# Transposing the second image into the convolution's banks, moving the attention-times-v products one step later, and residual corners on 32x32 tiles

## What was changed

Four things change. The transposes of the second image's exponentials go to the convolution's two banks (1 and 2) and no longer wait until the first image's copies have left banks 5 and 6; the first scores of the next unit wait for the first image's copies only, the convolution's first tap for the second image's. The products with v (`attn3_v`) and their copy (`copy_w`) are done one step later, after the next unit's first scores and the column sums. The last unit's column sums and products stand before the residual. In the residual the two off-diagonal 128x128 blocks, in which the band reaches only a corner, are replaced by one 32x32 corner each, still of 512 columns.

```diff
@@ -305,6 +305,7 @@
         ps_x, ps_t, ps_q = bank[0], bank[3], bank[4]
         ps_c = [bank[1], bank[2]]
         ring = [bank[5], bank[6]]
+        turned = [bank[5], bank[6], bank[1], bank[2]]
         W_COLS = 2 * PAIRS * VS
         CS_COL, GM_COL, GV_COL = W_COLS, W_COLS + 8, W_COLS + 10
         ps_w = bank[7]
@@ -489,6 +490,8 @@
                     if tap == 0:
                         since(eng, s_pad, u)
                         since(eng, s_cvt, u, 1)
+                        for k in range(2, 4):
+                            since(eng, s_e3t[k], u, 3)
                         eng.nop(nofuse=True)
                     dy, dx = divmod(tap, KS)
                     for half, img in ((0, 0), (1, 1), (0, 1), (1, 0)):
@@ -546,7 +549,7 @@
                         since(eng, s_kd, u)
                     for b in range(2):
                         if n == 0:
-                            since(eng, s_e3t[2 + b], u, 1)
+                            since(eng, s_e3t[b], u, 1)
                         else:
                             nth(eng, s_exp, u, PAIRS, b)
                     for img in range(2):
@@ -561,19 +564,14 @@
                     nth(eng, s_exp, u, PAIRS, PAIRS - 1)
                     for tile in range(2):
                         k = 2 * img + tile
-                        if k >= 2:
-                            since(eng, s_e3t[k - 2], u)
+                        if k == 2:
+                            since(eng, s_cvt, min(u + 2, NU - 1) if isinstance(u, int) else u + 2)
                         for p in range(PAIRS):
-                            ins = eng.transpose(ring[tile][:, p * P:(p + 1) * P],
+                            ins = eng.transpose(turned[k][:, p * P:(p + 1) * P],
                                                 e3[:, img, p, tile * P:(tile + 1) * P], ident[:, :])
                         ins.then_inc(s_tr, 1)
 
                 def attn3_v(u, par):
-                    since(eng, s_vd, u)
-                    since(eng, s_wd, u, 1)
-                    since(eng, s_csd, u, 1)
-                    front = u + FRONT
-                    since(eng, s_gve, min(front, NU - 1) if isinstance(u, int) else front)
                     for k in range(4):
                         since(eng, s_e3t[k], u)
                     for img in range(2):
@@ -589,7 +587,9 @@
 
                 def column_sums(u, par):
                     since(eng, s_a, u)
-                    since(eng, s_wd, u)
+                    since(eng, s_wd, u, 1)
+                    front = u + FRONT
+                    since(eng, s_gve, min(front, NU - 1) if isinstance(u, int) else front)
                     for n in range(PAIRS):
                         for j in range(P // CT):
                             ins = eng.matmul(ps_w[j * CT:(j + 1) * CT, CS_COL + 2 * n:CS_COL + 2 * n + 2],
@@ -609,6 +609,7 @@
                         sim(u, par, 0)
                     if sums:
                         column_sums(u - 1, 1 - par)
+                        attn3_v(u - 1, 1 - par)
                     if front:
                         x_by_channel(u + FRONT, 1 - par)
                     taps_of(0, 5)
@@ -634,16 +635,22 @@
                         conv_by_token(u + 2, par)
                     if back:
                         attn3_by_token(u, 1)
-                        attn3_v(u, par)
 
                 def residual(h):
 
                     for a in range(2):
                         if h >= 2:
                             eng.wait_ge(s_resd[a], h - 1)
-                        for b in range(2):
-                            ins = eng.matmul(res_bank(h, a)[:, :], toep[:, h, b, a * P:(a + 1) * P],
-                                             v_by_image[:, :, b, h * D:(h + 1) * D], start=(b == 0), stop=(b == 1))
+                        eng.matmul(res_bank(h, a)[:, :], toep[:, h, a, a * P:(a + 1) * P],
+                                   v_by_image[:, :, a, h * D:(h + 1) * D], start=True, stop=False,
+                                   skip_group_check=True)
+
+                    low, high = slice(0, CT), slice(P - CT, P)
+                    for a, rows, cols in ((0, low, high), (1, high, low)):
+                        ins = eng.matmul(res_bank(h, a)[cols, :],
+                                         toep[rows, h, 1 - a, a * P + cols.start:a * P + cols.stop],
+                                         v_by_image[rows, :, 1 - a, h * D:(h + 1) * D], start=False, stop=True,
+                                         skip_group_check=True)
                         ins.then_inc(s_res, 1)
 
                 def scale():
@@ -658,10 +665,10 @@
                 eng.wait_ge(s_toep, 16 * HEADS)
                 for par in range(2):
                     eng.wait_ge(s_vst[par], 16 * NU // 2)
+                column_sums(NU - 1, (NU - 1) % 2)
+                attn3_v(NU - 1, (NU - 1) % 2)
                 for h in range(HEADS):
                     residual(h)
-                    if h == 1:
-                        column_sums(NU - 1, (NU - 1) % 2)
                     if h == 5:
                         scale()
 
@@ -773,7 +780,6 @@
 
                 def copy_w(u):
                     by_pair = ps_w[:, 0:W_COLS].rearrange("p (n c) -> p n c", c=VS)
-                    since(eng, s_wr, u)
                     eng.reciprocal(rr3[:, :].rearrange("p (n o) -> p n o", o=1), by_pair[:, :, 2 * D:VS]).then_inc(s_r3, 1)
                     since(eng, s_r3, u)
                     for hh in range(2):
@@ -785,7 +791,7 @@
                     ins.then_inc(s_wd, 1)
 
                 def keep_column_sums(u):
-                    since(eng, s_cs, u)
+                    since(eng, s_wr, u)
                     eng.tensor_copy(cs_all[:, bass.ds(u, 1), :].rearrange("p u (n i) -> p (u n) i", i=2),
                                     ps_w[:, CS_COL:CS_COL + 8].rearrange("p (n c) -> p n c", c=2))\
                        .then_inc(s_csd, 1)
@@ -796,6 +802,7 @@
                             maxima(u, 0, b)
                     if sums:
                         keep_column_sums(u - 1)
+                        copy_w(u - 1)
                     if front:
                         channel_moments(u + FRONT)
                     if proj:
@@ -820,8 +827,6 @@
                         landmark_k(u + 1, 1 - par)
                     if conv_:
                         add_t(u + 2, par)
-                    if back:
-                        copy_w(u)
 
                 def copy_residual(h):
                     eng.wait_ge(s_res, 2 * h + 2)
@@ -844,10 +849,10 @@
                     eng.tensor_scalar(rc[:, 1:2], ps_w[:, 2 * P:2 * P + 1], -1.0, None, ALU.mult)
 
                 steps(eng, run)
+                keep_column_sums(NU - 1)
+                copy_w(NU - 1)
                 for h in range(HEADS):
                     copy_residual(h)
-                    if h == 1:
-                        keep_column_sums(NU - 1)
                     if h == 3:
                         scale()
 
@@ -898,7 +903,7 @@
 
                 def copy_attn3(u, k):
                     nth(eng, s_tr, u, 4, k)
-                    eng.activation(e3t[:, k // 2, k % 2, :], ring[k % 2][:, :], ACT.Copy).then_inc(s_e3t[k], 1)
+                    eng.activation(e3t[:, k // 2, k % 2, :], turned[k][:, :], ACT.Copy).then_inc(s_e3t[k], 1)
 
                 def run(u, par, front, conv_, proj, back, sums):
                     if back:
```

## The computation

```python
x = x + conv(_gn(x), kernel, bias)                       # 3x3, 8 groups
t = tokens(x);  nx = layernorm(_ln_t(t));  q, k, v = split(nx @ w_qkv)
attn1 = softmax(q @ k_l.T);  attn2 = softmax(q_l @ k_l.T);  attn3 = softmax(q_l @ k.T)
out = attn1 @ pinv(attn2) @ (attn3 @ v)                  # pinv: 6 iterations
out = out + conv1d_over_tokens(v, res_kernel)            # 33 taps, one kernel for each head
t = t + (_ln_t(t) * omega + out @ w_out + b_out);  t = t + ffn(_ln_t(t))
```

## The kernel as it stood

| | before |
|---|---|
| device time, median of 3 | 957.75 us (952.91 to 958.09) |
| the profiled execution | 955.19 us, span 953.5 us |
| TensorE matmul (PE), busy | 811.6 us (85%) |
| VectorE (DVE), busy | 613.5 us (64%) |
| ScalarE (ACT), busy | 430.2 us (45%) |
| GpSimd (POOL), busy | 316.1 us (33%) |
| residual convolution, with the last column sums and the scale | 358.7 to 389.4 us of the span |

### One profiled run, no edit

The page is one execution under the profiler, slowest core; times in us unless marked ns, Lnnn a source line. Parts: engine busy times, 40 slices in busy tenths (PEclk is TensorE's granted clock), DMA queues, the critical chain, the costliest instruction groups (busy, mean ns, idle before and its releaser), DMA issues.

```text
span 953.5 us, 34970 instructions
## 1 busy us (share of the span) xinstructions
PE 811.6 (85%) x14618; PEld 580.7 (61%) x14618; DVE 613.5 (64%) x2279; ACT 430.2 (45%) x937; POOL 316.1 (33%) x497
## 2 busy tenths in 40 slices
PE   3169888898899879799899899899999998998975
PEld 2045555555656554597767667767767768767552
DVE  3147686777777742478757666666667577487452
ACT  0024453455445451255445546545545545555433
POOL 1334454655655720200600701502403404206114
PEclk9679998999999979899999999999999999999987
DMA  4422232222322210201011010010010010010000
GB/s 136 106 56 57 58 82 74 67 55 76 89 55 69 78 57 1 67 1 47 3 29 41 3 46 25 4 46 25 2 47 25 2 46 25 2 47 3 23 2 22
DMA packets 86052, 40.54 MB, mean 43 GB/s; under 512 B 56748, under 2 KB 77740, under 8 KB 85932
## 3 DMA queue, kind: packets, MB, share of 16 engines
q1 hardware_dynamic: 85932, 38.80, 15.0%
HBM read 15.46 MB, written 15.21 MB: 32 GB/s over the span
## 4 chain that ended last, share of the span: by engine, by line
PE 40%; DVE 14%; POOL 2%; issue 1%; SPq 0%; ACT 0%; DVEq 0%; DMA 0%; POOLq 0%
PE psum L1163 19%; PE psum L1253 6%; PE psum L1202 4%; PE psum L1208 4%; PE psum L1219 2%; POOL o_t L1598 2%; DVE dt L1408 2%; PE psum L1249 1%; PE psum L1260 1%; DVE e L1436 1%; DVE mx L1435 1%; DVE bst L1455 1%; DVE st L1397 1%; DVE t L1452 1%; PE psum L1233 1%
## 5 line engine op out<-in xcount | busy, mean ns | idle before, releaser
L1163 PEld LDWEIGHTS psum<-dt,s2c 64*64 64x64 f32 x3072 | 114.1, 134 | 43.4 <-issue 43.3
L1163 PE MATMUL psum<-dt,s2c 64*64 64x80 f32 x3072 | 127.3, 233 | 15.0 <-DVE et L1410 15.0
L1315 ACT ACTIVATE s2c<-psum 128x256 f32<-128x256 f32 x192 | 73.8, 384 | 139.4 <-PE psum L1163 137.4
L1163 PE MATMUL psum<-st 64*64 64x80 f32 x3072 | 127.5, 235 | 2.0 <-DVE st L1426 1.4
L1163 PEld LDWEIGHTS psum<-st 64*64 64x64 f32 x3072 | 115.8, 137 | 18.0 <-issue 15.7
L1597 POOL TENSOR_TENSOR seen<-ones 128x1 f32<-128x1 f32 x16 | 3.1, 194 | 372.2 <-DVE o_t L1444 372.2
L1408 DVE SCALAR_TENSOR_TENSOR dt<-st,psum 128x256 f32<-128x256 f32 x192 | 79.2, 412 | 34.4 <-ACT s2c L1315 34.3
L1322 ACT ACTIVATE st<-psum 128x256 f32<-128x256 f32 x160 | 59.8, 384 | 54.0 <-PE psum L1163 52.3
L496 PE MATMUL psum<-pad,wconv 64*64 64x256 f32 x1152 | 78.1, 416 | 0.0
L1202 PE MATMUL psum<-klblk,b_q 128*128 128x512 f32 x128 | 68.2, 636 | 10.2 <-DVE e L1436 10.2
L891 ACT ACTIVATE e<-psum,nm 128x256 f32<-128x256 f32 x128 | 50.2, 475 | 56.6 <-DVE nm L753 56.2
(11 more groups left out here) (198 smaller groups left out, 1604.9 us busy)
## 6 DMA issues: line engine op xcount, KB each, us to landing
xs<-in_x SPq DMA_DIRECT2D x16, 256.0 KB, 3.6
q_dram<-qsb SPq DMA_DIRECT2D x16, 256.0 KB, 2.0
v_all<-v_s SPq DMA_DIRECT2D x16, 256.0 KB, 3.6
y_all<-y_s SPq DMA_DIRECT2D x16, 256.0 KB, 3.5
a_dram<-a_st SPq DMA_DIRECT2D x16, 256.0 KB, 3.4
aw<-a_dram SPq DMA_DIRECT2D x64, 64.0 KB, 2.4
b_q<-q_dram SPq DMA_DIRECT2D x16, 256.0 KB, 2.8
out<-fin SPq DMA_DIRECT2D x8, 512.0 KB, 3.3
```

Source lines behind the costliest of these rows:

```text
L1163: ins = eng.matmul(ps_p[q][r, i * SG:(i + 1) * SG], lhs[r, un, pr.start + i, 0:LM], rhs[r, un, pr.start + i, :], start=True, stop=True, sk ...
L1315: eng.activation(s2c[:, un, pr, :], src[:, :, 0:LM], ACT.Copy, scale=0.25).then_inc(s_s2, 1)
```

## Timing with the edit

Change in run time: +0.66%.

The changed kernel takes 964.55 us (median of 11 runs, 959.77 to 968.96) where the kernel before takes 957.75 us (11 runs, 952.91 to 959.73). The ratio is 1.0066, with a 95% interval of 1.0042 to 1.0089: slower by two thirds of a per cent. The profiled execution took 960.53 us, 4 us less than the median; its span is 958.8 us, and in the profiled executions the mean granted clock of TensorE (the share of its full clock that it was allowed) fell from 0.953 to 0.940. Over all 11 runs of the changed kernel the median of this clock is 0.940 too (0.934 to 0.944).

What follows compares the result with a forecast made beforehand. The prediction took the load of x to bound most first-half steps and the residual to bound the time by itself. From 957.75 us it took 0, 2 and 5 us, giving about 950.5 us, range 942 to 957.

Steps and rivals of the forecast that it cites:

- 2 us in the last steps: Last steps, which load no x: removed waits save about 1.5 us where loads stop, less behind, together 2 us.
- 5 us in the residual: Residual: four full passes and two corner matmuls a head save 0.4 to 0.8 us, eight heads about 5 us.
- So I put these steps at 0: First-half steps that load x: the removed 1.55 us wait gains 0, as TensorE then waits some 2.0 us for x.
- the ring through the load of x: Most first-half steps: VectorE's addition frees the buffer, x loads, TensorE transposes, next addition; 18.30 us a step, not shortened.
- the clock behind the longer pause: Some 13 loading steps: 2.0 us pause halves TensorE's clock, 1 us or more each, about 965 us; slower by over 0.5%: 0.09.

## Review

### Why the prediction was wrong

The forecast was 950.5 us (942 to 957), made of three terms: nothing in the steps that load x, 2 us in the last steps, 5 us in the residual. Measured were 964.55 us, which is 6.8 us above the kernel before.

**The main cause is TensorE's clock.** Moving the products with v one step later, in front of the wait for x, put the column sums, the products and the whole wait behind each other, and the clock came to half its rate in more of the steps. In one step of the changed kernel TensorE waited 1.85 us for x, and the next 40 passes of the convolution took 4.08 us instead of 2.39 us, with a granted clock of 0.50 in their middle. That step took 19.95 us instead of about 18.2. Six of eleven steps had a lowered clock (mean 0.92 or less), against two in the kernel before; four of the six are the first four, with waits for x of 2.35 to 3.33 us or a stall of 2.25 us, and two are among the seven later ones. Summed over the eleven steps, length times (1 - clock) is about 5.2 us in each of the three kernels that leave the products where they were, 12.2 us in the changed one, 12.1 us with narrow matmuls put into its wait and 1.7 us with wide ones.

With the new banks and the corners but the products left where they were, the kernel took 948.61 us, 16 us less than the changed one (on another chip, where the kernel before took 957.45 us). On that chip, with 1.56 us of matmuls of no use put into the wait the kernel took 946.16 us; with the same instructions of 2 columns each it took 959.78 us. These 13.6 us are the price of the clock: the mean granted clock of a run has a median of 0.956 in the first and 0.940 in the second.

Span times (1 - mean granted clock), which also counts a lowered clock while TensorE is idle, has a median of 57.5 us in the changed kernel and 46.3 us in the kernel before, 11.2 us more; what is left of the span fell by 4.8 us, where 7 had been forecast (by 7.4 us in the one profiled execution of each). The Trainium skill, page "TensorE: Matmul & The Clock Gate", section "What's actually happening", names two clocks, 2.4 and 1.2 GHz, chosen by how busy the engine has lately been. The trace agrees as to the two clocks, with 1.00 and 0.50 granted in stretches of the same passes (2.39 or 4.08 us for 40). It does not show which step will be slow: passes behind waits of 1.98 and 2.02 us kept the full clock.

**The step that failed** is "So I put these steps at 0". It rested on the ring through the load of x, and took it that a wait moved inside the ring is free. Measured were 7.6 us more for the eleven steps together (216.4 against 208.9 us), and their clock lost, summed step by step, grew by 7.0 us (12.2 against 5.2). The ring itself was read correctly for the later steps: those at full clock take 18.1 to 18.35 us before and after, and in the seven later steps the wait for x grew from at most 0.53 us to between 1.85 and 2.03 us, as forecast (some 2.0); in three of the first four it was 2.35 to 3.33 us. But moving the wait took away the work that had parted two pauses, and that cost the clock. The forecast did name the clock behind the longer pause as the strongest way to a slower kernel and gave 965 us for it, but only a chance of 0.09 for any slower kernel. That 965 us is so close to 964.55 is in part luck: it assumed the loss in each of some 13 steps at 1 us or more, while six of eleven were slowed, two of which had been slow before, at about 1.7 us each in the later steps. Of the 5.3 us between the two profiled spans, 7.6 us lie in the eleven steps, 2.1 us ahead of them and in the second half, and 4.4 us were won back in between.

**The last steps** were put at 2 us. From the transposes of x in the last step that has them to the first matmul of the second half it is 97.6 us before (296.52 to 394.12, at a mean clock of 0.92), 94.4 us with the corners alone (0.90), 91.5 us with the banks as well (0.93) and 88.4 us with everything and work in the wait (296.50 to 384.95, 0.93). The 3 us between the second and the third are all clock (0.10 of 94.4 us against 0.07 of 91.5 us), so nothing is seen of the new banks there. The move brings about 3 us at the same clock: the term was of the right kind and somewhat small. Of this the changed kernel itself shows less (93.2 us): a stall of 2.09 us in its last products lies in this stretch, and its clock is 0.90 there. So this stretch, residual included, came out 4.4 us shorter, where 7 us had been forecast for the last steps and the residual together.

**The residual** was put at 5 us: 2.89 us a head instead of 3.43 us is 4.3 us for eight heads, and alone it gave 5.4 us by the medians. Mechanism and size were right. Two corner matmuls that overlap take 0.98 us, within the 0.9 to 1.3 us forecast; the two full matmuls of a head took 1.91 us together, not 1.72. The Trainium skill, same page, section "Why this matters for your kernels", says that a matmul of 32 rows takes as long as one of 128 and that the gain is in tiles running side by side. The trace agrees: a pass of a corner is recorded with 600 ns (median), a pass of a full block with 592 ns, and four corner passes took 0.98 us where four full ones one behind the other take 1.72 us.

**What was not in the forecast**: TensorE stopped without a wait for another engine in the middle of the moved products, for 2.25 us at the end of the first of the eleven steps, 3.34 us at the end of the last and 2.09 us behind the last step, in the one trace of the changed kernel. The kernel before has one such stall, of 1.90 us. With two more matmuls in each step the stall of 3.34 us was 1.0 us, whether these had 384 columns or 2, yet the two kernels differ by 13.6 us: the stalls do not explain that difference. A few us of the changed kernel's time may be due to them; how much of the median is was not measured. That stalls of this kind are late instructions is only a guess.

### What to carry to other kernels

When a wait is taken off one place of a ring and comes back at another, ask what work it is now next to: joined with another pause it can cost the clock of the work behind it. Compare the mean granted clock of both kernels first, over several runs, and compare what is left of both spans without span times (1 - clock) before looking for another cause. If a load sets the pace anyway, keep work between the pauses, or put work into them: here a kernel that computes more was 18 us faster than the changed one (946.16 against 964.55 us, on two chips with the kernel before at 957.45 and 957.75 us).

### What the runs showed of the hardware

The clock fell in some steps and not in others that look the same in the timeline: of neighbouring steps of the changed kernel with waits of 1.98, 1.85 and 2.02 us for x (173.14, 191.24, 211.19), only the middle one was slowed. In the seven later steps two kernels with a similar longest pause (1.55 us ahead of the products in the kernel before, 1.3 to 1.55 us ahead of x with the narrow matmuls) had none and three slowed steps. A lowered clock among these seven also stands in the kernel with the corners alone (0.94 and 0.89 in two neighbouring steps), so it is no mark of the move alone. What the move adds lies mostly in the first four steps: all four are slowed (0.92 or less) in the changed kernel and with the narrow matmuls, two in the kernel before and one with the corners alone. Nor does the length of a wait decide it where work was put in: with 1.56 us of wide matmuls a wait of 2.20 us for x behind them was followed by taps at full clock, one of 1.92 us by slow ones. Between the kernel before and the one with narrow matmuls it is the stretch around the pause that differs: with the narrow matmuls the column sums, the products with v and the pause follow each other, while before the scores stood between the two pauses. Whether the small size of these matmuls matters or only the time without work was not tried.
